# Dividing attention weights behind the mix instead of ahead of it, in a four-layer graph network

## The chip, the cores and the metric

The kernel runs on one core of a Trainium2 chip. The metric is the device time of one execution in microseconds (us). Before the change it is 1585.41 us, the median of three runs (1581.10, 1585.41, 1590.45). The engines are TensorE (PE in the profile; its weight loads are PEld), VectorE (DVE), ScalarE (ACT), GpSimd (POOL) and SyncE (SP), which issues the transfers. Each engine takes its instructions strictly in order.

## The reference

Four layers with a layer norm behind each, for 64 graphs of 128 nodes with 256 features, all in fp32. The change lies in the third layer, masked attention with 8 heads of 32 features:

```python
qkv = (x @ w_qkv).reshape(b, n, 3, H, hd).transpose(2, 0, 3, 1, 4)
q, k, v = (qkv[0], qkv[1], qkv[2])
attn = jnp.einsum('bhnd,bhmd->bhnm', q, k) * scale
attn = jnp.where(attn_mask[None, None] == 0, -jnp.inf, attn)
attn = jax.nn.softmax(attn, axis=-1)
o = jnp.einsum('bhnm,bhmd->bhnd', attn, v).transpose(0, 2, 1, 3).reshape(b, n, d)
o = o @ w_proj + b_proj
...
```

The first two layers are a product with the adjacency matrix and a graph attention. The fourth is a gated unit with three steps; each multiplies by the adjacency matrix, forms the gates r and z and a candidate, and updates the state h.

## The kernel before

**Tiling.** The 64 graphs go through in 16 groups of four (G = 4). A tile holds 128 nodes or 128 features on the partitions. To keep fp32 precision with the faster matmul type, each operand is split into a rounded part (hi) and a remainder (lo), and a product is three matmuls (lines 258 to 260). The hi part is a copy by ScalarE, the lo part a subtraction by VectorE.

**Order.** Five long strings (TENSOR_ORDER, SCALAR_ORDER, VECTOR_ORDER, POOL_ORDER, SYNC_ORDER, lines 40 to 82) give by hand the order of the parts in one repeat. An entry such as m_olo.3+2 means: part m_olo, number 3, of the group that lies 2 ahead. c_ parts belong to the first two layers, m_ parts to the attention, g_ parts to the gated unit; so a repeat works on up to four groups at once, one per layer stage. The function run (line 262) writes out the first repeats, loops over the middle ones, and writes out the last. Semaphores carry every dependence between engines, so an instruction whose input is late holds up all that stands behind it on its engine.

**The attention of one group.** For each graph (block b, 0 to 3) and each half of the heads (k_, 0 or 1; half number n = 2b + k_):
- score (L1033): three matmuls into the PSUM tile MP, one bank per half.
- m_max (p_max, L795 to 808): VectorE adds the mask, finds the row maximum and writes P to SBUF.
- m_exp (p_exp, L540 to 547): ScalarE takes the exponential in place and sums each row into pden.
- m_prd (p_reciprocal, L810 to 813): VectorE inverts the sums, 128x4 values, into prd.
- m_pnorm (p_norm, L436 to 441): GpSimd multiplies P by prd, 128x512 in SBUF.
- m_turn (turn, L1048): TensorE transposes P, four 128x128 blocks, into MP.
- m_ptcopy (L549 to 554): ScalarE copies them to PT.

When both halves are there, m_mix (mix, L1061) multiplies PT with V into bank 0 of MP, 16 small matmuls; the output holds features on partitions. Then m_ohi (L556 to 561) copies it to khi on ScalarE, and m_olo (L815 to 818) subtracts on VectorE into klo; both are halves of k_both in the profile. The projection m_proj (proj, L1070) waits for o_lo of all four blocks, and m_obias (L820 to 826) adds its bias. Layer norms, a residual and the transposes of x3 follow (x3_norm, L834 to 844).

**Around it.** MP has two banks only: the scores of blocks 2 and 3 wait for o_lo of the block two before, and the turn of block 3's first half waits for o_lo of block 2. In VECTOR_ORDER m_olo.0 stands behind g_update.1, m_olo.1 ahead of g_rh.2, m_olo.2 behind g_zsum.3, and the end of the attention reads

```python
m_olo.2+2 g_hlo.2+1 c_stats.2+3 g_update.3+1 m_olo.3+2 c_eluin.1+3 g_alo.4+1 m_obias.0+2 g_hlo.3+1
```

c_eluin (L765 to 773) and c_eluout (L775 to 781) are the activation of the second layer; g_rh (L866) multiplies r and h, g_rlo (L873) is the remainder of that, g_alo (L851) that of the adjacency product. c_enorm (L425) is GpSimd's other division, that of the second layer. On TensorE the end of the attention reads m_mix.3, g_a.4 (eight matmuls of hn with the adjacency matrix, four per half), m_proj.0.

Of the kernel before, what the change touches and what calls it, by code (L numbers as in the profile page):

```python
# [21 lines left out]
B, N, D = 64, 128, 256  # L22
G = 4
NG = B // G
KB = D // 128
H = 8
# [38 lines left out]
    c_ylo.0+3 c_ylo.1+3 g_stats+0 m_qlo.0+2 m_qlo.1+2 c_x1sum.0+3 c_stats.0+3 m_max.0+2 g_rsum.0+1  # L65
    c_x1sum.1+3 c_stats.1+3 m_max.1+2 g_rsum.1+1 g_zsum.0+1 g_rh.0+1 m_max.2+2 g_rh.1+1 m_prd.0+2
    m_prd.1+2 g_rlo.0+1 g_rlo.1+1 m_max.3+2 c_x1lo.0+3 g_zsum.1+1 c_x1lo.1+3 g_update.0+1 g_update.1+1
    m_olo.0+2 g_hlo.0+1 m_prd.2+2 g_hlo.1+1 m_max.4+2 m_max.5+2 g_alo.2+1 m_prd.3+2 g_alo.3+1 c_scores+3
    g_rsum.2+1 g_rsum.3+1 m_prd.4+2 m_prd.5+2 c_erd+3 m_olo.1+2 g_rh.2+1 g_rh.3+1 m_max.6+2 g_rlo.2+1
    m_max.7+2 g_rlo.3+1 c_eluin.0+3 m_prd.6+2 g_zsum.2+1 m_prd.7+2 c_eluout.0+3 g_update.2+1 g_zsum.3+1  # L70
    m_olo.2+2 g_hlo.2+1 c_stats.2+3 g_update.3+1 m_olo.3+2 c_eluin.1+3 g_alo.4+1 m_obias.0+2 g_hlo.3+1
    m_stats.0+2 m_obias.1+2 c_eluout.1+3 g_alo.5+1 m_stats.1+2 c_stats.3+3 g_rsum.4+1 m_x3sum.0+2
    g_rsum.5+1 g_rh.4+1 m_stats.2+2 g_rh.5+1 g_rlo.4+1 m_x3sum.1+2 g_rlo.5+1 m_stats.3+2 g_zsum.4+1
    g_zsum.5+1 m_norm1.0+2 m_norm1.1+2 g_update.4+1 g_update.5+1 m_x2lo.0+3 m_x2lo.1+3 m_h0lo+2 g_res+1
# [11 lines left out]
def gnn_stack(nc, x, adj, adj_t, w0, b0, w1, a_vec, beta, wqkv, wp, bp, gamma, lbeta,  # L86
# [5 lines left out]
    with ctx:  # L92
        def sb(name, shape, dt=F32):
            return ctx.enter_context(nc.sbuf_tensor(name, shape, dt))

        def sem(name):
            return ctx.enter_context(nc.semaphore(name))
# [272 lines left out]
        def _(pool):  # L370
# [64 lines left out]

            def p_norm(g, n):  # L436
                b, k_ = divmod(n, KB)
                pool.wait_ge(sc_rden, scores(g, n) + 1)
                p = P[b % 2][:, block_heads(k_), :]
                pool.tensor_tensor(p, p, prd[b % 2][:, block_heads(k_)].unsqueeze(2).to_broadcast((128, HB, N)),  # L440
                                   ALU.mult).then_inc(sc_norm, 1)

            def residual(g, i):
# [23 lines left out]
        def _(act):  # L467
# [81 lines left out]
            def pt_copy(g, n):  # L549
# [85 lines left out]
            def gate_weights():  # L635
# [19 lines left out]
        def _(dve):  # L655
# [270 lines left out]
        def _(pe):  # L926
# [106 lines left out]
            def score(g, n):  # L1033
                b, k_ = divmod(n, KB)
                if b == 0:
                    pe.wait_ge(q_lo, KB * g + KB)
                if b == 1:
                    pe.wait_ge(sc_max, scores(g, n - KB) + 1)
                if b % 2 == 0:
                    pe.wait_ge(k_spread, 16 * HB * (2 * g + b // 2 + 1))  # L1040
                if b >= 2 and k_ == 0:
                    pe.wait_ge(o_lo, G * g + b - 1)
                if b >= 2 and k_ == 1:
                    pe.wait_ge(pt_copied, scores(g, n - 2 * KB) + 1)
                three(pe, MP[:, k_, :], (fhi[:, k_, b, :], flo[:, k_, b, :]),
                      (kd_hi[:, k_, :, b % 2, :], kd_lo[:, k_, :, b % 2, :]), True, True).then_inc(sc_mm, 1)
# [123 lines left out]
```

## Time and profile before

| What | Value |
|---|---|
| median of three runs | 1585.41 us |
| span of the profiled execution | 1581.0 us |
| TensorE busy | 1438.1 us, 91% |
| VectorE busy | 1300.8 us, 82% |
| ScalarE busy | 1047.0 us, 66% |
| GpSimd busy | 600.8 us, 38% |
| GpSimd's division of the weights (L440) | 128 x 1292 ns = 163.5 us |
| VectorE's reciprocals (L813) | 128 x 164 ns = 18.4 us |
| mean granted clock of TensorE | 0.975 of full speed |

The span runs from the first to the last instruction of one execution; a small time lies around it. An engine's busy share is an average over stages that differ: the first 150 us fill the pipeline, the last 80 us empty it, and between them one repeat looks like the next. Matmuls overlap, so their single durations add up to more than their time on the engine. The timeline and the waits of one repeat say more than the totals.

### The profile page before, as it was taken

The page shows a single profiled execution, that of the slowest core. Times are in us where ns is not written, and L with a number is a line of the kernel's source. Part 1 is how long each engine was busy: PE and PEld are TensorE (multiplying, and loading weights), DVE is VectorE, ACT ScalarE, POOL GpSimd, SP SyncE. Part 2 cuts the span into 40 slices and gives each one's busy share as a digit, 9 for nine tenths or more (in the row PEclk, how much of TensorE's full clock was granted, in tenths as well). Part 3 has the DMA queues.
Part 4 walks back from the last instruction along what each step waited for, and adds up shares of the span by engine and source line. Part 5 has one row for each costly group of instructions (what it writes and reads, how often), then busy time and mean ns, then how long its engine had stood idle before and what let it go on. Part 6 is the DMA issues. An engine that isn't in the chain of part 4 may idle for free.

```text
span 1581.0 us, 28631 instructions
## 1 busy us (share of the span) xinstructions
PE 1438.1 (91%) x8768; PEld 1191.4 (75%) x8768; DVE 1300.8 (82%) x3824; ACT 1047.0 (66%) x2716; POOL 600.8 (38%) x843
## 2 busy tenths in 40 slices
PE   4757999999999999999999999999989999999985
PEld 3546788787777877777877787787778777877764
DVE  4555888989888898988889888898988889897765
ACT  3354858677585866758586675867668586867653
POOL 2243244535334452432435244343623434352400
PEclk8788999999999999999999999999999999999998
DMA  4101011020101102010110201001020110101000
GB/s 143 41 1 27 15 27 28 1 55 1 43 11 27 27 0 54 0 40 13 27 27 0 54 0 41 13 20 34 0 54 0 27 27 1 41 1 41 1 14 14
DMA packets 41257, 39.23 MB, mean 25 GB/s; under 512 B 3776, under 2 KB 41152, under 8 KB 41152
## 3 DMA queue, kind: packets, MB, share of 16 engines
q1 hardware_dynamic: 41152, 38.16, 9.3%
q14 instruction: 79, 0.65, 0.1%
q8 instruction: 26, 0.43, 0.1%
HBM read 12.98 MB, written 8.39 MB: 14 GB/s over the span
## 4 chain that ended last, share of the span: by engine, by line
PE 41%; DVE 32%; issue 13%; ACT 11%; POOL 1%; DVEq 0%; DMA 0%; ACTq 0%; SPq 0%; POOLq 0%
PE MP L258 4%; DVE r_lo L876 4%; PE MP L260 4%; PE MP L259 4%; DVE x L842 3%; PE GP L258 3%; PE GP L959 3%; ACT p L545 3%; PE GP L260 3%; PE GP L259 3%; DVE p L803 3%; PE GQ L258 3%; PE GQ L259 2%; PE GQ L260 2%; DVE rt L870 2%
## 5 line engine op out<-in xcount | busy, mean ns | idle before, releaser
L440 POOL TENSOR_TENSOR p<-p,prd 128x512 f32<-128x512 f32 x128 | 163.5, 1292 | 307.2 <-DVE prd L813 307.2
L545 ACT ACTIVATE p<-p,pnm 128x128 f32<-128x128 f32 x512 | 199.2, 395 | 33.2 <-DVE pnm L807 32.8
L258 PE MATMUL GP<-a_lo,w_hi 128*128 128x512 f32 x384 | 156.3, 407 | 0.0
L260 PE MATMUL GP<-a_hi,w_hi 128*128 128x512 f32 x384 | 151.9, 396 | 0.0
L259 PE MATMUL GP<-a_hi,w_lo 128*128 128x512 f32 x384 | 151.8, 395 | 0.0
L803 DVE CUSTOM_DVE_ANT_0 p<-MP,mask 128x128 f32<-128x128 f32 x512 | 117.8, 285 | 15.6 <-issue 15.6
L389 POOL TENSOR_TENSOR gln_ve<-gln_mv,eps 128x4 f32<-128x4 f32 x16 | 3.2, 203 | 330.9 <-DVE gln_mv L714 330.9
L545 ACT ACTIVATION_READ_ACCUMULATOR p<-p,pnm 128x1 f32 x512 | 98.5, 192 | 0.0
L605 ACT ACTIVATE zt<-zt,bias_z 128x512 f32<-128x512 f32 x96 | 68.9, 717 | 43.6 <-DVE zt L881 43.2
L258 PE MATMUL CP<-w_lo,c_hi 128*128 128x256 f32 (+1 forms) x256 | 77.9, 304 | 19.3 <-DVE c_lo L733 17.8
L860 DVE TENSOR_TENSOR rt<-GP,hu 128x512 f32<-128x512 f32 x96 | 66.3, 690 | 35.3 <-PE GP L260 33.6
L590 ACT ACTIVATE hu<-GQ 128x512 f32<-128x512 f32 x96 | 55.4, 591 | 55.2 <-PE GQ L260 55.2
L876 DVE TENSOR_TENSOR r_lo<-rt,r_hi 128x512 fp32r<-128x512 f32 x96 | 87.3, 922 | 2.7 <-ACT r_hi L600 2.3
L870 DVE SCALAR_TENSOR_TENSOR rt<-rt,ht 128x512 f32<-128x512 f32 x96 | 89.2, 941 | 0.4 <-ACT rt L595 0.4
L258 PE MATMUL GP<-r_lo,u_hi 128*128 128x512 f32 x192 | 78.9, 411 | 11.1 <-DVE r_lo L876 11.0
L612 ACT ACTIVATE hv<-GP,bias_v 128x512 f32<-128x512 f32 x96 | 65.3, 680 | 32.0 <-PE GP L260 31.2
L595 ACT ACTIVATE rt<-rt,bias_r 128x512 f32<-128x512 f32 x96 | 68.6, 714 | 25.3 <-DVE rt L860 25.3
L260 PEld LDWEIGHTS GP<-a_hi,w_hi 128*128 128x128 f32 x384 | 72.1, 188 | 17.0
L259 PEld LDWEIGHTS GP<-a_hi,w_lo 128*128 128x128 f32 x384 | 72.2, 188 | 16.3
L258 PEld LDWEIGHTS GP<-a_lo,w_hi 128*128 128x128 f32 x384 | 72.2, 188 | 16.2 <-DVE a_lo L854 0.4
L258 PE MATMUL GQ<-h_lo,u_hi 128*128 128x512 f32 x192 | 79.4, 413 | 2.3 <-DVE hv L906 1.8
L854 DVE TENSOR_TENSOR a_lo<-GP,a_hi 128x512 fp32r<-128x512 f32 x96 | 64.5, 686 | 20.3 <-ACT a_hi L585 20.2
(198 smaller groups left out, 4895.8 us busy)
## 6 DMA issues: line engine op xcount, KB each, us to landing
kd_both<-k_both SPq DMA_DIRECT2D x128, 128.0 KB, 2.6
xin<-in_x SPq DMA_DIRECT2D x16, 512.0 KB, 3.5
out<-hv SPq DMA_DIRECT2D x16, 512.0 KB, 2.9
p<-in_w SPq DMA_DIRECT2D x2, 256.0 KB, 4.6
p<-in_wqkv SPq DMA_DIRECT2D x2, 256.0 KB, 5.5
pt<-in_w SPq DMA_DIRECT2D x2, 256.0 KB, 3.3
hu<-in_w SPq DMA_DIRECT2D x2, 256.0 KB, 4.4
rt<-in_w SPq DMA_DIRECT2D x2, 256.0 KB, 4.9
```

What stands on the lines that cost most here:

```text
L258: pe.matmul(dst, lhs[0], rhs[1], start=start, stop=False)
L259: pe.matmul(dst, lhs[1], rhs[0], start=False, stop=False)
L260: return pe.matmul(dst, lhs[0], rhs[0], start=False, stop=stop)
L440: pool.tensor_tensor(p, p, prd[b % 2][:, block_heads(k_)].unsqueeze(2).to_broadcast((128, HB, N)), ALU.mult).then_inc(sc_norm, 1)
L545: last = act.activation(p[:, h_, :], p[:, h_, :], ACT.Exp, bias=pnm[b % 2][:, h_:h_ + 1], scale=SCALE, accum_out=pden[b % 2][:, h_:h_ + 1])
L595: act.activation(rt[:, k_, :, :], rt[:, k_, :, :], ACT.Tanh, bias=bias_r[:, k_:k_ + 1], scale=0.5).then_inc(r_tanh, 1)
L605: act.activation(zt[:, k_, :, :], zt[:, k_, :, :], ACT.Tanh, bias=bias_z[:, k_:k_ + 1], scale=0.5).then_inc(z_tanh, 1)
L612: act.activation(hv[:, k_, :, :], feat(GP)[:, k_, :, :], ACT.Tanh, bias=bias_v[:, k_:k_ + 1]).then_inc(hv_tanh, 1)
L803: last = dve.tensor_tensor_reduce(p[:, h_, :], heads(MP)[:, h_, :], mask[:, :], 1.0, LOWEST, ALU.add, ALU.max, pmax[b % 2][:, h_:h_ + 1])
L860: dve.tensor_tensor(rt[:, k_, :, :], feat(GP)[:, k_, :, :], hu[:, k_, :, :], ALU.add).then_inc(r_sum, 1)
L870: dve.scalar_tensor_tensor(out=rt[:, k_, :, :], in0=rt[:, k_, :, :], scalar=1.0, in1=before(n)[:, k_, :, :], op0=ALU.add, op1=ALU.mult).th ...
L876: dve.tensor_tensor(rlo[:, k_, :, :], rt[:, k_, :, :], rhi[:, k_, :, :], ALU.subtract).then_inc(rh_lo, 1)
```

## The change

The division by the row sum moves from ahead of the transposes to behind the mix. GpSimd's p_norm is gone, and the turn waits for the exponential directly. The reciprocal is written 32 times over per head (128x4 heads become 128x128 values). Ahead of each mix TensorE transposes the two halves of it into bank 1 of MP, so that each feature row of the mixed output finds its head's factors. ScalarE copies them to inv (m_inv). VectorE multiplies the mixed output by inv into os (m_oscale). o_hi and o_lo then read os in SBUF and no longer PSUM. The scores and the turn that waited for o_lo now wait for o_scaled. In VectorE's order m_oscale takes the places of m_olo, and each m_olo stands some entries later; on ScalarE each m_inv stands right ahead of its m_ohi.

```diff
 SCALAR_ORDER
-    ... g_hncopy.0+1 m_ohi.0+2 g_hhi.1+1 m_exp.3+2 ...
+    ... g_hncopy.0+1 m_inv.0+2 m_ohi.0+2 g_hhi.1+1 m_exp.3+2 ...
+    ... g_rtanh.2+1 m_inv.1+2 m_ohi.1+2 g_rtanh.3+1 ...
+    ... m_inv.2+2 m_ohi.2+2 g_hhi.2+1 g_ztanh.3+1 g_vtanh.3+1 ... m_inv.3+2 m_ohi.3+2 g_ahi.4+1 g_hhi.3+1 ...
 VECTOR_ORDER
+    g_update.1+1 m_oscale.0+2 g_hlo.0+1 m_prd.2+2 m_olo.0+2 g_hlo.1+1 ...
+    c_erd+3 m_oscale.1+2 g_rh.2+1 g_rh.3+1 m_olo.1+2 m_max.6+2 ...
+    g_zsum.3+1 m_oscale.2+2 g_hlo.2+1 c_stats.2+3 m_olo.2+2 g_update.3+1 m_oscale.3+2 c_eluin.1+3 g_alo.4+1
+    m_olo.3+2 m_obias.0+2 g_hlo.3+1 ...
 POOL_ORDER
-    m_pnorm.0+2 ... m_pnorm.7+2
...
+            def inv_copy(g, b):
+                act.wait_ge(inv_mm, G * g + b + 1)
+                act.activation(inv[:, :, :], MP[:, 1, 0:KB * N].rearrange("p (k n) -> p k n", k=KB),
+                               ACT.Copy).then_inc(inv_copied, 1)
             def o_hi_part(g, b):
-                act.wait_ge(o_mm, G * g + b + 1)
+                act.wait_ge(o_scaled, G * g + b + 1)
...
-                act.activation(khi[:, :, b, :], MP[:, 0, 0:KB * N].rearrange("p (k n) -> p k n", k=KB),
-                               ACT.Copy).then_inc(o_hi, 1)
+                act.activation(khi[:, :, b, :], os[:, :, :], ACT.Copy).then_inc(o_hi, 1)
...
-                dve.reciprocal(prd[b % 2][:, block_heads(k_)], pden[b % 2][:, block_heads(k_)]).then_inc(sc_rden, 1)
+                dve.reciprocal(prd[b % 2][:, block_heads(k_), :],
+                               pden[b % 2][:, block_heads(k_)].unsqueeze(2).to_broadcast((128, HB, HD))).then_inc(sc_rden, 1)
+            def o_scale_part(g, b):
+                dve.wait_ge(o_mm, G * g + b + 1)
+                dve.wait_ge(inv_copied, G * g + b + 1)
...
+                dve.tensor_tensor(os[:, :, :], ps, inv[:, :, :], ALU.mult).then_inc(o_scaled, 1)
             def o_lo_part(g, b):
...
-                dve.tensor_tensor(klo[:, :, b, :], ps, khi[:, :, b, :], ALU.subtract).then_inc(o_lo, 1)
+                dve.tensor_tensor(klo[:, :, b, :], os[:, :, :], khi[:, :, b, :], ALU.subtract).then_inc(o_lo, 1)
...
             def turn(g, n):
-                pe.wait_ge(sc_norm, scores(g, n) + 1)
+                pe.wait_ge(sc_exp, scores(g, n) + 1)
...
-                    pe.wait_ge(o_lo, G * g + b)
+                    pe.wait_ge(o_scaled, G * g + b)
...
             def mix(g, b):
                 pe.wait_ge(pt_copied, scores(g, KB * b + KB))
+                pe.wait_ge(sc_rden, scores(g, KB * b + KB))
+                for k_ in range(KB):
+                    over = prd[b % 2][:, block_heads(k_), :].rearrange("p h d -> p (h d)")
+                    last = pe.transpose(MP[:, 1, k_ * N:k_ * N + N], over, ident[:, :])
+                last.then_inc(inv_mm, 1)
```

## Rows read from the trace of the kernel before

**Rows 1.** Busy time by engine in one repeat; columns: window, length, engines, clock, DMA
```profile
core 0: us, PE busy (x) PEld busy (x) DVE busy (x) ACT busy (x) POOL busy (x), PEclk, DMA share, GB/s
700.22:793.45 93.23, 88.41 (x550) 73.25 (x548) 81.17 (x238) 64.74 (x169) 37.64 (x52) 1.00 0.09 23
```

**Rows 2.** TensorE's waits from 700 to 793.3 us: total, times, longest
```profile
PE CP L258 <- DVE c_lo L733: 1.4, 1, 1.4
PE MP L953 <- DVE x L842: 1.3, 1, 1.3
PE GP L258 <- DVE r_lo L876: 1.0, 1, 1.0
PE MP L953 <- ACT h_hi L578: 0.3, 1, 0.3
PE MP L1058 <- DVE k_both L818: 0.3, 1, 0.3
PE MP L258 <- DVE k_both L818: 0.3, 1, 0.3
```

**Rows 3.** VectorE's timeline: start, length, instruction; four beside GpSimd's divisions, one alone
```profile
713.34 2.90 DVE L876 TENSOR_TENSOR r_lo<-rt,r_hi 128x512 fp32r<-128x512 f32 x2 [0.15 <-ACT r_hi L600]
...
736.25 2.65 DVE L870 SCALAR_TENSOR_TENSOR rt<-rt,ht 128x512 f32<-128x512 f32 x2
...
744.02 1.05 DVE L778 SCALAR_TENSOR_TENSOR hs<-hs,mn 128x512 f32<-128x512 f32 x1
745.11 1.41 DVE L781 SCALAR_TENSOR_TENSOR mn<-hs,x 128x512 f32<-128x512 f32 x1
...
766.77 0.68 DVE L876 TENSOR_TENSOR r_lo<-rt,r_hi 128x512 fp32r<-128x512 f32 x1
```

**Rows 4.** GpSimd's timeline beside them
```profile
713.20 2.49 POOL L440 TENSOR_TENSOR p<-p,prd 128x512 f32<-128x512 f32 x2 [3.50 <-DVE prd L813]
...
735.87 1.04 POOL L427 TENSOR_TENSOR mn<-mn,erd 128x512 f32<-128x512 f32 x1 [5.75 <-DVE erd L763]
736.87 2.93 POOL L440 TENSOR_TENSOR p<-p,prd 128x512 f32<-128x512 f32 x2
743.49 2.49 POOL L440 TENSOR_TENSOR p<-p,prd 128x512 f32<-128x512 f32 x2 [3.69 <-DVE prd L813]
```

**Rows 5.** TensorE's timeline: four transposes, the products behind mix.3, the projection's start
```profile
729.17 0.60 PE L1058 MATMUL MP<-ident,p 128*128 128x128 f32 x4
...
752.18 1.16 PE L959 MATMUL GP<-adjt_s,hn 128*128 128x128 f32 x8
753.61 0.39 PE L258 MATMUL MP<-wp_lo,k_both 128*128 128x256 f32 x1 [0.27 <-DVE k_both L818]
```

**Rows 6.** VectorE's timeline from the last o_lo to the bias sum
```profile
753.14 0.42 DVE L818 TENSOR_TENSOR k_both<-MP,k_both 128x256 fp32r<-128x256 f32 x1
753.48 0.74 DVE L769 SCALAR_TENSOR_TENSOR hs<-hs,beta_s,CP 128x512 f32<-128x512 f32 x1
754.25 0.43 DVE L773 TENSOR_SCALAR mn<-hs 128x512 f32<-128x512 f32 x1
754.59 0.69 DVE L854 TENSOR_TENSOR a_lo<-GP,a_hi 128x512 fp32r<-128x512 f32 x1
755.33 0.69 DVE L825 TENSOR_TENSOR ob<-MP,bp_s 128x512 f32<-128x512 f32 x1
```

**Rows 7.** VectorE's timeline: three narrow reciprocals in a row
```profile
735.50 0.23 DVE L813 RECIPROCAL prd<-pden 128x4 f32<-128x4 f32 x2
735.64 0.15 DVE L763 RECIPROCAL erd<-eden 128x4 f32<-128x4 f32 x1
```

**Rows 8.** ScalarE's timeline: o_hi of block 2 and the copy behind it
```profile
747.06 0.39 ACT L560 ACTIVATE k_both<-MP 128x256 fp32r<-128x256 f32 x1 [0.76 <-PE MP L1066]
748.68 0.63 ACT L617 ACTIVATE h_hi<-ht 128x512 fp32r<-128x512 f32 x1 [1.24 <-DVE ht L894]
```

**Rows 9.** TensorE's timeline while the pipeline fills: a turn that waits for the division
```profile
88.26 0.66 PE L1058 MATMUL MP<-ident,p 128*128 128x128 f32 x4 [1.65 <-POOL p L440]
```

**Rows 10.** Busy time by engine in two stretches while the pipeline fills
```profile
100.00:103.00 3.00, 1.24 (x22) 1.00 (x23) 2.92 (x7) 1.04 (x3) 1.32 (x1) 1.00 0.00 0
103.00:106.00 3.00, 3.00 (x25) 2.04 (x23) 0.20 (x3) 1.19 (x2) 1.19 (x4) 0.53 0.03 5
```

More of the change, by code:

```diff
@@ L65 @@
     c_ylo.0+3 c_ylo.1+3 g_stats+0 m_qlo.0+2 m_qlo.1+2 c_x1sum.0+3 c_stats.0+3 m_max.0+2 g_rsum.0+1
[L66 to L74, printed above, removed]
@@ L75 @@
-    m_klo.0+3 m_klo.1+3 g_alo.0+2 g_alo.1+2
+    c_x1sum.1+3 c_stats.1+3 m_max.1+2 g_rsum.1+1 g_zsum.0+1 g_rh.0+1 m_max.2+2 g_rh.1+1 m_prd.0+2 m_prd.1+2
+    g_rlo.0+1 g_rlo.1+1 m_max.3+2 c_x1lo.0+3 g_zsum.1+1 c_x1lo.1+3 g_update.0+1 g_update.1+1 m_oscale.0+2
+    g_hlo.0+1 m_prd.2+2 m_olo.0+2 g_hlo.1+1 m_max.4+2 m_max.5+2 g_alo.2+1 m_prd.3+2 g_alo.3+1 c_scores+3
+    g_rsum.2+1 g_rsum.3+1 m_prd.4+2 m_prd.5+2 c_erd+3 m_oscale.1+2 g_rh.2+1 g_rh.3+1 m_olo.1+2 m_max.6+2
+    g_rlo.2+1 m_max.7+2 g_rlo.3+1 c_eluin.0+3 m_prd.6+2 g_zsum.2+1 m_prd.7+2 c_eluout.0+3 g_update.2+1
@@ L76 @@
+    g_zsum.3+1 m_oscale.2+2 g_hlo.2+1 c_stats.2+3 m_olo.2+2 g_update.3+1 m_oscale.3+2 c_eluin.1+3 g_alo.4+1
+    m_olo.3+2 m_obias.0+2 g_hlo.3+1 m_stats.0+2 m_obias.1+2 c_eluout.1+3 g_alo.5+1 m_stats.1+2 c_stats.3+3
+    g_rsum.4+1 m_x3sum.0+2 g_rsum.5+1 g_rh.4+1 m_stats.2+2 g_rh.5+1 g_rlo.4+1 m_x3sum.1+2 g_rlo.5+1
+    m_stats.3+2 g_zsum.4+1 g_zsum.5+1 m_norm1.0+2 m_norm1.1+2 g_update.4+1 g_update.5+1 m_x2lo.0+3
+    m_x2lo.1+3 m_h0lo+2 g_res+1 m_klo.0+3 m_klo.1+3 g_alo.0+2 g_alo.1+2
 """
 POOL_ORDER = """
-    c_xb+3 g_rstd+0 m_x2b+2 m_keep+1 c_rstd.0+3 c_rstd.1+3 m_pnorm.0+2 m_pnorm.1+2 m_pnorm.2+2 m_pnorm.3+2
@@ L79 @@
-    c_enorm+3 m_pnorm.4+2 m_pnorm.5+2 m_pnorm.6+2 m_pnorm.7+2 c_rstd.2+3 m_residual.0+2 m_rstd.0+2
+    c_xb+3 g_rstd+0 m_x2b+2 m_keep+1 c_rstd.0+3 c_rstd.1+3     c_enorm+3 c_rstd.2+3 m_residual.0+2 m_rstd.0+2
     m_residual.1+2 m_gamma.0+2 m_rstd.1+2 c_rstd.3+3 m_gamma.1+2 m_rstd.2+2 m_rstd.3+2
@@ L142, in gnn_stack @@
         PT = [sb(f"pt{i}", [128, H, N]) for i in range(2)]
-        pmax, pnm, pden, prd = ([sb(f"{n}{i}", [128, H]) for i in range(2)] for n in ("pmax", "pnm", "pden", "prd"))
+        pmax, pnm, pden = ([sb(f"{n}{i}", [128, H]) for i in range(2)] for n in ("pmax", "pnm", "pden"))
+        prd = [sb(f"prd{i}", [128, H, HD]) for i in range(2)]
+        inv = sb("inv", [128, KB, N])
+        os = sb("os", [128, KB, N])
         ob = sb("ob", [128, G, D])
@@ L211, in gnn_stack @@
         q_mm, q_hi, q_lo = sem("q_mm"), sem("q_hi"), sem("q_lo")
-        sc_mm, sc_max, sc_nm, sc_exp, sc_rden, sc_norm = (sem(n) for n in ("sc_mm", "sc_max", "sc_nm", "sc_exp", "sc_rden", "sc_norm"))
+        sc_mm, sc_max, sc_nm, sc_exp, sc_rden = (sem(n) for n in ("sc_mm", "sc_max", "sc_nm", "sc_exp", "sc_rden"))
         pt_mm, pt_copied = sem("pt_mm"), sem("pt_copied")
-        o_mm, o_hi, o_lo = sem("o_mm"), sem("o_hi"), sem("o_lo")
+        inv_mm, inv_copied = sem("inv_mm"), sem("inv_copied")
+        o_mm, o_scaled, o_hi, o_lo = sem("o_mm"), sem("o_scaled"), sem("o_hi"), sem("o_lo")
         proj_mm, o_biased, on_scaled, res_sum, x3p = (sem(n) for n in ("proj_mm", "o_biased", "on_scaled", "res_sum", "x3p"))
@@ L434, in x2b_part @@
                                    ALU.add).then_inc(x2b_done, 1)
[L436 to L441, printed above, removed]
             def residual(g, i):
@@ L460, in keep_x3 @@
                                    ALU.mult).then_inc(x3_copied, 1)
-            run(POOL_ORDER, {"c_xb": xb, "c_rstd": c_rstd_part, "c_enorm": e_norm_part, "m_x2b": x2b_part, "m_pnorm": p_norm,
+            run(POOL_ORDER, {"c_xb": xb, "c_rstd": c_rstd_part, "c_enorm": e_norm_part, "m_x2b": x2b_part,
                              "m_rstd": m_rstd_part, "m_residual": residual, "m_gamma": times_gamma, "m_keep": keep_x3,
@@ L812, in p_reciprocal @@
                 dve.wait_ge(sc_exp, scores(g, n) + 1)
-                dve.reciprocal(prd[b % 2][:, block_heads(k_)], pden[b % 2][:, block_heads(k_)]).then_inc(sc_rden, 1)
+                dve.reciprocal(prd[b % 2][:, block_heads(k_), :],
[3 more added lines that the diff above has]
+                dve.wait_ge(inv_copied, G * g + b + 1)
+                if b or later(g):
+                    dve.wait_ge(o_lo, G * g + b)
+                ps = MP[:, 0, 0:KB * N].rearrange("p (k n) -> p k n", k=KB)
+                dve.tensor_tensor(os[:, :, :], ps, inv[:, :, :], ALU.mult).then_inc(o_scaled, 1)
             def o_lo_part(g, b):
                 dve.wait_ge(o_hi, G * g + b + 1)
-                ps = MP[:, 0, 0:KB * N].rearrange("p (k n) -> p k n", k=KB)
-                dve.tensor_tensor(klo[:, :, b, :], ps, khi[:, :, b, :], ALU.subtract).then_inc(o_lo, 1)
+                dve.tensor_tensor(klo[:, :, b, :], os[:, :, :], khi[:, :, b, :], ALU.subtract).then_inc(o_lo, 1)
             def o_bias(g, i):
@@ L1041, in score @@
                 if b >= 2 and k_ == 0:
-                    pe.wait_ge(o_lo, G * g + b - 1)
+                    pe.wait_ge(o_scaled, G * g + b - 1)
                 if b >= 2 and k_ == 1:
                     pe.wait_ge(pt_copied, scores(g, n - 2 * KB) + 1)
+                    pe.wait_ge(inv_copied, G * g + b - 1)
                 three(pe, MP[:, k_, :], (fhi[:, k_, b, :], flo[:, k_, b, :]),
```

12 lines of the change are left out of this document (6 added, 6 removed).

## Prediction

> **What bounds the kernel now.** I read four views, in this order. The windows cut one repeat of the main loop out of the span: TensorE is busy 88.41 of 93.23 us, VectorE 81.17, ScalarE 64.74, GpSimd 37.64, at full granted clock [rows 1]. So TensorE sets the pace and has under 5 us to lose per group of four graphs. TensorE's waits in that repeat name the gaps [rows 2]: 1.4, 1.3 and 0.3 us at places that this change doesn't touch (c_lo, x3, h_hi), 1.0 for r_lo, 0.3 for k_both ahead of the turn of block 3, 0.3 for k_both ahead of the projection. No row says that TensorE waits for GpSimd's division: in the steady part the division is hidden. It has an indirect price, which the timelines of VectorE and GpSimd show together. While GpSimd divides from 713.20 to 715.69, VectorE's two r_lo, with both operands in SBUF, take 2.90 us; one such instruction alone takes 0.68 [rows 3, 4]. The same happens at 736.25 (two in 2.65) and at 744.02 and 745.11 (1.05 and 1.41). The surplus is 2.90 - 1.36 = 1.54, 2.65 - 1.36 = 1.29 and 2.46 - 1.36 = 1.10, together 3.9 us per group. The first is the cause of the 1.0 us that TensorE waits for r_lo.
>
> The Trainium skill (SBUF — State Buffer, Who interferes with whom) says that a VectorE instruction with two SBUF inputs and a GpSimd instruction that reads SBUF shut each other out, and that the later one waits for the whole of the other. By that rule alone the change would be a gain; the trace agrees on the conflict [rows 3, 4], and the sum below shows why it isn't enough.
>
> **The change, part by part.** I follow one group, on the clock of the repeat from 700 to 793 us.
>
> GpSimd loses eight divisions per group. Nothing waits for them but the turns, so the gain lies in the three VectorE stretches.
>
> TensorE gets two transposes ahead of each mix. Four like them span 0.60 us end to end [rows 5], so two cost at most 0.30; marginally, as in a full pipeline, about 0.1 each. I take 0.22: 4 x 0.22 = 0.9 us per group, on the engine that sets the pace, bounds 0.5 to 1.2.
>
> VectorE's reciprocal grows from 128x4 to 128x128. The trace shows no wide one. Two narrow ones and a third start within 0.14 us [rows 7], 0.07 each. Floor: no more than now, 0. Ceiling: 0.6 each, that of a four times wider two-operand instruction (0.68) [rows 3]. I take 0.13, since 128 elements at the step of the 128x256 instruction (0.42 for 256) [rows 6] come to 0.2, and 0.07 is there now.
>
> The Trainium skill (VectorE: DVE Perf Modes, First, the fixed hardware budget) says that the reciprocal is an iterative divide with a repeat count of 8. Were that eight passes per element, one would cost by estimate some 1.1 us, from that page's 0.96 GHz, and the four in the stretch below some 55 us in all. The narrow rows show no sign of it, but four elements are too few to rule it out.
>
> The scaling (o_scale) takes the place of the old o_lo, 128x256 with one PSUM operand: 0.42 for 0.42, nothing gained or lost. The new o_lo comes on top, four per group, 0.42 long and about 0.34 from start to start; bounds 0.34 to 0.85, the upper one if GpSimd gets in its way as it does in [rows 3], since both its operands are now in SBUF. ScalarE gets a copy of the reciprocals, 0.39 each [rows 8], and o_hi now waits for o_scale. ScalarE has time, but its queue is in order: behind o_hi.1 stands the tanh of r, behind o_hi.2 stand h_hi, the tanh of z and the tanh of the candidate, behind o_hi.3 stands a_hi.
>
> Waits: the turn of block 3 and the scores of blocks 2 and 3 wait for o_scale, which stands where o_lo stood, so they lose nothing. The projection still waits for all four o_lo. And o_lo.3 now stands behind c_eluin.1 and g_alo.4 in VectorE's order. That is the place that decides.
>
> Now the sum, up to the start of the projection, which is at 753.61 today, 0.05 us behind the end of o_lo.3 at 753.56 [rows 5, 6].
> - TensorE starts the run of matmuls behind r_lo 0.95 earlier and gives 0.22 back at mix.0: VectorE's stretch from the r sums of step two starts 0.73 earlier.
> - Reciprocals 4 to 7 lie in that stretch: + 4 x 0.13 = 0.5.
> - The r x h pair loses two divisions, but GpSimd's other division (mn, 1.04 us at 735.87) [rows 4] stays and still meets the first; the tanh for the second now stands behind o_hi.1. Of 1.29 I count 0.45 (bounds 0 and 1.29).
> - The elu pair loses its whole surplus: -1.1.
> - o_lo.1 and o_lo.2 come on top: +0.7.
> - h_lo.2 must wait for h_hi.2, which stands behind o_hi.2, which waits for o_scale.2: 0.39 + 0.63 [rows 8] and hand-overs, +1.1 (bounds 0 and 1.2).
> - Together -0.73 + 0.5 - 0.45 - 1.1 + 0.7 + 1.1 = 0: o_scale.3 ends about where o_lo.3 ends now, 753.6.
> - Behind it come c_eluin.1 (753.48 to 754.59, 1.1), g_alo.4 (0.7 with its end) and o_lo.3 (0.4) [rows 6]: +2.1 net of overlaps.
>
> So the projection starts 2.1 us later than today. TensorE can't pass it, being in order: what it has ahead (mix.3, the four adjacency products at 752.18) ends near 753, and a gap of about 2.5 us opens where 0.27 stands now. The 0.9 us of added transposes lie inside this, not on top. Today c_eluin.1 and g_alo.4 run while TensorE does the projection, and the bias sum starts at 755.33 right behind both [rows 6]; after the change VectorE has nothing to do in that time, so all that follows up to x3 shifts by the same 2.1.
>
> Groups 1 to 14 have this full pattern: 14 x 2.1 = 29 us. Group 0 runs before the pipeline is full, and there TensorE does wait for the division (1.65 us at 88.26) [rows 9] and for copies behind it: I count -1.5. Group 15 has no c_eluin.1 beside it: 0.7 + 0.4 against the 0.95 gained, 0. Sum +28 us on the profiled span of 1581.0, 1609. The span lies at the lowest of the three runs (1581.1), their median 4.4 above it; on the median the same sum gives 1613.
>
> **Rivals.**
> Faster: the end of the surplus outweighs all. If VectorE reaches o_lo.3 before TensorE has finished the products of 752.18, the projection waits for nothing, and what is left is -0.95 - 0.28 - 0.27 + 0.9 = -0.6 per group, 9 us in all: 1576. With part of VectorE's time passed on as well, down to 1565. For it speak 3.9 us of surplus; against it, that only the 1.29 and the 1.10 lie ahead of the projection in the same run, and VectorE gets 8 x 0.13 + 4 x 0.34 = 2.4 new microseconds. It decides from the point at which VectorE runs 2.3 us earlier than I count.
>
> About the same: the ScalarE queue holds VectorE up less than I take (0 in place of 1.1) and the r x h pair gains all 1.29: 2.1 - 1.1 - 0.8 = +0.2 per group, 1588.
>
> Clock: the new gap lets the granted clock fall. After a stretch in which TensorE was busy 1.24 of 3 us, the next three microseconds ran at 0.53 of full speed, that is mostly at the lower of the two levels, 1.2 instead of 2.4 GHz [rows 10]. A gap of 2.5 us is more than the 1.4 that occur today at full clock [rows 1, 2]. At half clock some 3 us of work cost 1.5 more; in every group that is +21, 1634; it need not be in every one.
>
> Slow reciprocal: at a row's ceiling of 0.6 in place of 0.13 the four in the stretch add 1.9 per group, +26, 1639. The narrow rows, at 0.07 a step, speak for a cheap one.
>
> That the change doesn't do what it says can only mean that the stretched VectorE pairs aren't due to the division; then 0.73, 0.45 and 1.1 fall away, the projection starts 4.4 later, 1585 + 62 = 1647. [rows 3] and [rows 4] coincide too well for that.
>
> **How the numbers follow.** Chances: forecast 0.55, clock 0.10, slow reciprocal 0.08, no relief 0.03, same 0.11, faster 0.13. The time is the forecast's, 1613. The low bounds of its terms together give 1588, the ceiling of the reciprocal alone 1639. The range runs from 1583 to 1643: it takes in the forecast, the clock and most of "same", and leaves out faster and the slow ends. This measurement can tell about 0.5%, 8 us, from no change. Faster 0.13, same 0.11, slower 0.76.
>
> **What would show it.** Right: the r_lo pair in about 1.3 us and TensorE's wait of 1.0 for it gone; the elu pair at 0.7 each; a wide reciprocal near 0.3; TensorE's wait for the last o_lo ahead of the projection grown from 0.3 to about 2.3 us per group; a repeat of about 95.3 us in place of 93.23. Wrong: the projection's wait stays near 0.3 (then it's the faster rival), reciprocals near 1 us, half clock in the steady windows, or a new wait elsewhere, above all of TensorE for the copies of the turned weights behind the ScalarE stall at o_hi.2.

## The result, and the profile after

| | before | after |
|---|---|---|
| median on the same chip | 1587.55 us (1581.1 to 1590.45) | 1635.97 us (1633.07 to 1638.54) |
| ratio, 95% interval | | 1.0312, 1.0282 to 1.0343 |
| span of the profiled execution | 1581.0 us | 1631.3 us |

The change makes the kernel 3.1% slower. The direction was forecast, and the time lies within the range (1583 to 1643), but the loss is 48 us where 28 were forecast.

The first view of the kernel after is that of VectorE's groups of instructions. Columns: instruction, shape and count, busy us in all and mean ns of one, idle time ahead of it.

```profile
L813 DVE RECIPROCAL prd<-pden 128x128 f32<-128x128 f32 x128 | 116.5, 931 | 0.0
L823 DVE TENSOR_TENSOR os<-MP,inv 128x256 f32<-128x256 f32 x64 | 26.3, 410 | 6.5 <-PE MP L1081 6.4
L827 DVE TENSOR_TENSOR k_both<-os,k_both 128x256 fp32r<-128x256 f32 x64 | 25.3, 396 | 0.5 <-ACT k_both L561 0.5
```

A reciprocal takes 931 ns where the narrow one took 164. The scaling and the new o_lo cost 0.41 and 0.40, as assumed. VectorE's timeline, at the three stretches of [rows 3] and at the end of [rows 6] (start, length, instruction, wait ahead of it):

```profile
1020.23 1.76 DVE L813 RECIPROCAL prd<-pden 128x128 f32<-128x128 f32 x2
1021.90 1.22 DVE L885 TENSOR_TENSOR r_lo<-rt,r_hi 128x512 fp32r<-128x512 f32 x2
...
1042.56 1.75 DVE L813 RECIPROCAL prd<-pden 128x128 f32<-128x128 f32 x2
...
1044.58 2.04 DVE L879 SCALAR_TENSOR_TENSOR rt<-rt,ht 128x512 f32<-128x512 f32 x2
...
1053.56 0.63 DVE L778 SCALAR_TENSOR_TENSOR hs<-hs,mn 128x512 f32<-128x512 f32 x1
1054.22 0.69 DVE L781 SCALAR_TENSOR_TENSOR mn<-hs,x 128x512 f32<-128x512 f32 x1
...
1058.98 0.69 DVE L909 TENSOR_TENSOR h_lo<-ht,h_hi 128x512 fp32r<-128x512 f32 x1 [1.00 <-ACT h_hi L617]
...
1062.97 0.41 DVE L823 TENSOR_TENSOR os<-MP,inv 128x256 f32<-128x256 f32 x1
1063.31 0.73 DVE L769 SCALAR_TENSOR_TENSOR hs<-hs,beta_s,CP 128x512 f32<-128x512 f32 x1
1064.07 0.43 DVE L773 TENSOR_SCALAR mn<-hs 128x512 f32<-128x512 f32 x1
1064.42 0.68 DVE L863 TENSOR_TENSOR a_lo<-GP,a_hi 128x512 fp32r<-128x512 f32 x1
1065.02 0.41 DVE L827 TENSOR_TENSOR k_both<-os,k_both 128x256 fp32r<-128x256 f32 x1
```

The surplus of the three stretches is gone or smaller: 1.22 us in place of 2.90, 2.04 in place of 2.65, 0.63 and 0.69 in place of 1.05 and 1.41. In their place stand the reciprocals, 1.75 us a pair, that is 0.86 from start to start. And o_lo.3 ends 2.05 us behind the end of o_scale.3. TensorE's waits in the same repeat (972 to 1067.3 us; in all, times, longest), where [rows 2] showed those of before:

```profile
PE MP L261 <- DVE k_both L827: 2.2, 1, 2.2
PE MP L1076 <- ACT pt L550: 2.1, 2, 1.2
PE MP L962 <- DVE x L851: 1.2, 1, 1.2
PE MP L261 <- DVE os L823: 0.4, 1, 0.4
PE MP L962 <- ACT h_hi L578: 0.3, 1, 0.3
```

The wait for r_lo is gone. The projection waits 2.2 us for o_lo.3, as forecast 2.3. New, and not in the forecast's sum, are 2.1 us ahead of two mixes for ScalarE's copies of the turned weights. Busy time by engine in two repeats, in the columns of [rows 1]:

```profile
876.07:972.18 96.11, 89.88 (x558) 75.41 (x557) 83.74 (x241) 65.89 (x173) 27.08 (x44) 0.98 0.09 22
972.18:1067.20 95.02, 88.77 (x558) 74.33 (x557) 83.77 (x242) 65.89 (x173) 27.24 (x44) 1.00 0.09 22
```

Repeats alternate between 95.0 us at full granted clock and 96.1 at 0.98. The windows around the projection of the longer one show where the clock falls:

```profile
968.00:970.00 2.00, 0.78 (x3) 0.78 (x4) 1.17 (x3) 0.57 (x2) 0.00 (x0) 0.74 0.00 0
970.00:972.00 2.00, 2.00 (x12) 2.00 (x11) 0.00 (x0) 0.00 (x0) 0.00 (x0) 0.50 0.00 0
972.00:974.00 2.00, 2.00 (x17) 2.00 (x16) 1.81 (x4) 1.21 (x3) 1.04 (x1) 0.91 0.00 0
```

TensorE stood idle for most of 968 to 970; the clock was at 0.50, the lower level of 1.2 GHz, in the next two microseconds, and back at full speed soon after.

Last, a gain that nobody forecast. VectorE's waits, over the whole span, show at the loop's first instruction, in the kernel before:

```profile
DVE c_lo L733 <- issue: 46.2, 10, 4.7
```

and its timeline there, in the repeat of [rows 1]:

```profile
790.35 1.29 DVE L733 TENSOR_TENSOR c_lo<-CP,c_hi 128x512 fp32r<-128x512 f32 x2 [4.57 <-issue]
```

Behind each of the ten jumps back of the loop VectorE stood 4.6 us without anything to wait for that the profile shows. After, the same place has an ordinary wait:

```profile
1004.12 1.29 DVE L733 TENSOR_TENSOR c_lo<-CP,c_hi 128x512 fp32r<-128x512 f32 x2 [1.40 <-ACT c_hi L476]
```

Only the ten repeats of before that follow a jump have this stall; the groups that are written out ahead of and behind the loop don't. By the starts of the bias sum, a group takes 93.2 to 93.3 us inside before's loop and 90.2 to 90.3 outside. So an undisturbed group of before takes 90.3, and one of after 95.0: the change really costs 4.7 us per group (5.8 in those at the lower clock), and the vanished stall hides 3 of them in ten groups.

### The profile page after: what moved, and what is told of

Same layout as the page of the kernel before. It is cut to its first block, busy times and chain, and to the rows that moved or that the text cites. A ratio compares the mean times of both kernels' runs of the same rounds, so it can differ in the third digit from the quotient of the medians.

```text
span 1631.3 us, 28943 instructions
## 1 busy us (share of the span) xinstructions
PE 1455.5 (89%) x8896; PEld 1215.0 (74%) x8896; DVE 1353.3 (83%) x3888; ACT 1065.8 (65%) x2780; POOL 435.2 (27%) x715
## 4 chain that ended last, share of the span: by engine, by line
PE 55%; DVE 28%; ACT 8%; issue 7%; POOL 1%; DMA 0%; DVEq 0%; SPq 0%; ACTq 0%; POOLq 0%
PE MP L261 6%; PE MP L263 5%; PE MP L262 5%; PE GP L261 4%; PE GP L263 4%; PE GP L262 4%; PE GQ L261 3%; PE GQ L262 3%; PE GQ L263 3%; DVE x L851 3%; DVE prd L813 3%; PE GP L968 3%; DVE rt L879 2%; PE CP L261 2%; DVE r_lo L885 2%
## 5 line engine op out<-in xcount | busy, mean ns | idle before, releaser
L430 POOL TENSOR_TENSOR mn<-mn,erd 128x512 f32<-128x512 f32 x16 | 16.7, 1042 | 418.0 <-DVE erd L763 418.0
L813 DVE RECIPROCAL prd<-pden 128x128 f32<-128x128 f32 x128 | 116.5, 931 | 0.0
L605 ACT ACTIVATE zt<-zt,bias_z 128x512 f32<-128x512 f32 x96 | 68.7, 715 | 54.4 <-DVE zt L890 54.4
L392 POOL TENSOR_TENSOR cln_ve<-cln_mv,eps 128x2 f32<-128x2 f32 x64 | 13.6, 213 | 294.5 <-DVE cln_mv L714 294.5
L561 ACT ACTIVATE k_both<-os 128x256 fp32r<-128x256 f32 x64 | 26.7, 417 | 89.5 <-DVE os L823 89.5
L443 POOL TENSOR_TENSOR x2b<-ob,x2b 128x512 f32<-128x512 f32 x32 | 46.9, 1466 | 142.9 <-DVE ob L834 142.9
L879 DVE SCALAR_TENSOR_TENSOR rt<-rt,ht 128x512 f32<-128x512 f32 x96 | 79.6, 841 | 0.9 <-ACT rt L595 0.9
```

Of the source, the lines that this page charges most:

```text
L605: act.activation(zt[:, k_, :, :], zt[:, k_, :, :], ACT.Tanh, bias=bias_z[:, k_:k_ + 1], scale=0.5).then_inc(z_tanh, 1)
L813: dve.reciprocal(prd[b % 2][:, block_heads(k_), :], pden[b % 2][:, block_heads(k_)].unsqueeze(2).to_broadcast((128, HB, HD))).then_inc(sc_ ...
L879: dve.scalar_tensor_tensor(out=rt[:, k_, :, :], in0=rt[:, k_, :, :], scalar=1.0, in1=before(n)[:, k_, :, :], op0=ALU.add, op1=ALU.mult).th ...
```

## Experiments

Theory A: the loss per group is (1) four or so of the eight wide reciprocals in the stretch of VectorE's queue that sets the end, and (2) o_lo.3 behind c_eluin.1 and g_alo.4; the half clock follows from (2); VectorE's stall at the jump depends on where its code lies. Rivals: ScalarE's queue, in which o_hi waits for o_scale (89.5 us in all), sets the time (B); TensorE's added transposes do (C); the clock has nothing to do with the gap (D); the stall belonged to the division (E).

### Narrow reciprocals

GpSimd, whose divisions are gone, spreads the narrow reciprocals ahead of the transpose.

```diff
-                dve.reciprocal(prd[b % 2][:, block_heads(k_), :], pden[...].unsqueeze(2).to_broadcast((128, HB, HD)))
+                dve.reciprocal(prd[b % 2][:, block_heads(k_)], pden[b % 2][:, block_heads(k_)])
+            def p_widen(g, n):
+                pool.wait_ge(sc_rden, scores(g, n) + 1)
+                pool.tensor_tensor(wide[b % 2][:, block_heads(k_), :], one[:, :].unsqueeze(2).to_broadcast((128, HB, HD)),
+                                   prd[b % 2][:, block_heads(k_)].unsqueeze(2).to_broadcast((128, HB, HD)), ALU.mult)
-                    over = prd[b % 2][:, block_heads(k_), :] ...
+                    over = wide[b % 2][:, block_heads(k_), :] ...
```

> The changed kernel with one part undone: VectorE takes the reciprocal of 128x4 elements again, and GpSimd, which has lost its normalisation, spreads it to 128x128 in front of the transpose. Theory A (what the change costs is VectorE's time: eight wide reciprocals of 0.93 us per group, about four of them, 3 us, in the stretch of VectorE's queue that sets the end, and o_lo.3 behind two other items): a reciprocal takes 0.15 to 0.25 us again, the repeat falls from 95.0 to about 92 us, and the time from 1636 to about 1590 (1580 to 1600); up to 30 us more if the stall of VectorE at the loop's jump (4.57 us per repeat in the kernel before) comes back. Rival B (ScalarE's queue, where o_hi now waits for o_scale and holds the copies behind it, sets the time): 1636 within 8 us, and TensorE's waits of 2.1 us for pt stay. Rival C (the two added transposes per node on TensorE cost it): 1636 within 5 us.

Measured: 1597.01 us, ratio to the kernel before 1.0088 (1.0069 to 1.0107). The groups of VectorE, its reciprocals among them:

```profile
L822 DVE RECIPROCAL prd<-pden 128x4 f32<-128x4 f32 x128 | 18.4, 164 | 1.6 <-ACT p L550 1.6
```

Most repeats take 92.4 to 92.9 us: 2.5 less than 95.0, a little less than the 3 expected. TensorE's waits over the whole span, first the kernel after, then this one:

```profile
PE MP L261 <- DVE k_both L827: 35.0, 16, 2.2
PE MP L1076 <- ACT pt L550: 34.9, 31, 2.6
```

```profile
PE MP L263 <- DVE k_both L835: 35.0, 16, 2.2
...
PE MP L1084 <- ACT pt L559: 14.7, 17, 2.6
```

Rivals B and C fall as the main cause: both transposes and ScalarE's order are unchanged here. The wait for the copies, which looked like ScalarE's, drops by 20 us when VectorE's reciprocals shrink. ScalarE was held by VectorE: its waits for VectorE's sums of z, which stand ahead of the copies in its order, fall from 54.4 us in 32 times to 43.2 in 17. The wait for o_lo.3 stays at 2.2, as it should, and about every fourth repeat is still 1.3 to 1.6 us longer. The 2.5 us are a net figure, since the spreading on GpSimd may cost VectorE something that the kernel after doesn't pay.

### o_lo.3 directly behind o_scale.3

```diff
 VECTOR_ORDER
-    m_oscale.3+2 c_eluin.1+3 g_alo.4+1 m_olo.3+2 m_obias.0+2
+    m_oscale.3+2 m_olo.3+2 c_eluin.1+3 g_alo.4+1 m_obias.0+2
```

> The changed kernel with o_lo.3 moved in VectorE's order to directly behind o_scale.3, ahead of c_eluin.1 and g_alo.4. Theory A: the projection's wait for k_both falls from 2.2 us to about 0.6 to 1.0 (o_lo.3 can't start before ScalarE's o_hi of 0.4 us, so VectorE stands for that), the repeat falls by about 1.2 us to 94, the granted clock is 1.00 in every repeat, so that the alternate repeats lose their extra 1.1 us as well: 1636 - 16 x 1.2 - 6 = about 1611 (1603 to 1620). Rival B (ScalarE's queue sets the time): 1636 within 5 us, the wait goes over to another one of TensorE. Rival D (the gap of 2.2 us has no part in the half clock of every second repeat): repeats still alternate by 1.1 us.

Measured: 1605.32 us, ratio 1.0133 (1.0116 to 1.0150). VectorE's timeline at the end of the attention:

```profile
1048.99 0.42 DVE L823 TENSOR_TENSOR os<-MP,inv 128x256 f32<-128x256 f32 x1
1049.89 0.42 DVE L827 TENSOR_TENSOR k_both<-os,k_both 128x256 fp32r<-128x256 f32 x1 [0.48 <-ACT k_both L561]
```

and TensorE's:

```profile
1050.37 0.39 PE L261 MATMUL MP<-wp_lo,k_both 128*128 128x256 f32 x1 [1.09 <-DVE k_both L827]
```

Busy time by engine in two repeats in a row:

```profile
770.93:864.68 93.75, 88.64 (x558) 74.20 (x557) 83.81 (x242) 65.85 (x173) 27.06 (x44) 1.00 0.09 22
864.68:958.37 93.69, 88.59 (x558) 74.13 (x557) 83.81 (x241) 65.85 (x173) 27.03 (x44) 1.00 0.09 22
```

Even though VectorE stands idle 0.48 us for ScalarE's o_hi, the projection waits 1.1 us less, and no repeat falls to the lower clock: 93.7 in each, against 95.0 and 96.1. Rivals B and D fall. The gap alone doesn't set the clock, though. Just ahead of it TensorE also waits for the copies at the last mix: with 1.17 there and a gap of 2.23 the clock fell in every second repeat, with 0.62 and 2.23 (narrow reciprocals) in about every fourth, with 1.17 and 1.09 (here) in none.

### Both

> Both edits together: narrow reciprocal spread by GpSimd, and o_lo.3 directly behind o_scale.3. Theory A: the gains add, 1636 - 46 - 25 = about 1565 (1555 to 1580), faster than the kernel before (1587) as long as VectorE's stall at the loop's jump stays away, about 1595 if it comes back. Rival B: not below 1620.

Measured: 1572.49 us, ratio 0.9917 (0.9898 to 0.9937). Repeats take 91.4 us, without alternation:

```profile
751.50:842.95 91.45, 88.12 (x558) 74.58 (x557) 79.13 (x241) 65.94 (x173) 31.99 (x52) 1.00 0.09 23
842.95:934.37 91.42, 88.08 (x558) 74.53 (x557) 79.12 (x242) 65.92 (x173) 31.97 (x52) 1.00 0.09 23
```

The two gains nearly add (2.5 and 1.3 singly, 3.6 together). That this version beats the kernel before, by 0.8%, isn't the scheme's merit: 91.4 is still 1.1 more than before's 90.3 without the stall.

### The kernel before without the division

```diff
 POOL_ORDER
-    m_pnorm.0+2 ... m_pnorm.7+2
             def turn(g, n):
-                pe.wait_ge(sc_norm, scores(g, n) + 1)
+                pe.wait_ge(sc_exp, scores(g, n) + 1)
```

> The kernel before without the division: GpSimd's product with the reciprocal is left out, and the turn waits for the exponential itself, so the output lacks the division; VectorE's instructions are those of the kernel before. It prices what the change can gain at most. Theory A (relief of VectorE's slow rows beside GpSimd, about 2.3 us per group): 1587 - 16 x 2.3 = about 1550 (1540 to 1565), and the stall of 4.57 us at VectorE's jump stays in each of the 10 loop repeats, because VectorE's code is unchanged. Rival E (that stall came from GpSimd's work beside it, so the change itself takes it away): the stall is gone, and the time about 30 us less, 1520. Rival F (the relief is hidden, another wait takes its place): 1580 to 1590.

Measured: 1550.59 us, ratio 0.9787 (0.9770 to 0.9803). First VectorE's waits, then two windows, one repeat outside the loop and one inside:

```profile
DVE c_lo L733 <- issue: 46.1, 10, 4.7
```

```profile
290.97:379.28 88.31, 86.75 (x550) 73.61 (x549) 76.92 (x238) 64.79 (x169) 27.50 (x44) 1.00 0.10 25
741.04:831.49 90.45, 87.34 (x550) 73.52 (x549) 77.97 (x238) 64.68 (x169) 27.40 (x44) 1.00 0.09 24
```

The relief from GpSimd's divisions is real: 2.0 us per group outside the loop (90.3 to 88.3), 2.8 inside. The stall stays to the tenth of a microsecond, with GpSimd's work gone and VectorE's code unchanged. Rivals E and F fall. The distance from 88.3 to the 91.4 of the run before, 3.1 us, is what the detour behind the mix costs when the reciprocals are cheap and o_lo.3 stands well: by the windows, TensorE is busy 1.4 more (88.12 against 86.75, the transposes among it) and idle 1.8 more (3.33 against 1.56). Some of that may be the spreading on GpSimd, which the change itself doesn't have; no run separated these.

### Where VectorE's code lies

N one-column memsets go into VectorE's program, behind the remainder of the first weight and ahead of all its other work: 48, 16, 256, 128 and 240 of them in the kernel before, and 215 in the changed kernel. The 16 and 48 write a new tile, filler; the others write ob, which isn't in use yet. Where the loop begins and how long it is, is counted in instructions of VectorE's compiled code.

```diff
             rest(0, WEIGHTS[0:1])
+            for i in range(48):
+                dve.memset(filler[:, i:i + 1], 0.0)
```

> The kernel before, with 48 one-column memsets ahead of everything that VectorE computes, so that its loop stands 48 instructions later in its code (it begins at instruction 841 of VectorE's code in the kernel before, at 865 in the changed kernel, and is 316 and 324 long); nothing else is changed. Theory A (VectorE's stall of 4.57 us at each jump back is a matter of where the loop's code lies, and the changed kernel lost it only because its code is 24 instructions further on): the stall is gone in all 10 loop repeats, they fall from 93.3 to 90.3 us, the packets of the instruction queue fall from 79 to about 29, and the time to 1585 - 30 + 3 for the memsets = about 1557 (1550 to 1562). Rival E (the stall belongs to the division or to what stands beside it): 1585 to 1590, 79 packets.

> The same with 16 memsets. Theory A says that the stall is there in every loop repeat or in none: 1586 or about 1556, nothing between; it brackets the place between 16 and 24 instructions or below 16.

> The changed kernel with 215 one-column memsets ahead of VectorE's first work. Theory A: a loop of 324 instructions whose beginning is moved on by 215 lies badly again, as that of the kernel before did: c_lo is held by 4.5 us without a releaser at each jump, each of the 10 loop repeats is about 3 us longer (95.5 to 98.6) while those outside the loop stay at 95 to 96, the instruction queue takes about 79 packets again, and the time is 1636 + 30 + up to 13 for the memsets = 1660 to 1680. Rival E: repeats stay at 95 to 96, only the memsets are paid, 1636 to 1649.

> The kernel before with 256 one-column memsets ahead of VectorE's work (its loop begins at instruction 1097 in place of 841). Of the placements seen, 841 (loop of 316) stalls at the jump and takes 79 packets of code; 857, 865 and 889 don't stall and take 28 to 30; 1080 (the changed kernel, loop of 324) takes 80 and doesn't stall. Theory A2 (code comes in blocks whose borders repeat every 256 instructions, or a divisor of it, and the stall is a matter of where the loop lies between them): the stall of 4.57 us is there again in all 10 loop repeats, 79 packets, 1584 + up to 15 for the memsets. Rival H (no such period): no stall, and about 1556 + up to 15.

> The same with 128 memsets (the loop begins at 969). By theory A2 with borders every 128 instructions the stall and the 79 packets are there again; with borders every 256 instructions neither is, and the loop repeats take 90.3 us.

> The same with 240 memsets: the loop begins at 1081, where the loop of the changed kernel with 215 memsets began (1080), which fetched its code in every repeat and showed no stall. If the place alone decides, this one takes about 79 packets and has no stall: loop repeats of 90.3 us. If the stall needs the code of the kernel before (its 316 instructions, or the wait for c_hi being shorter than the fetch), it stalls: 93.3 us.

| kernel | loop begins at | stall at the jump | packets of code | loop repeat, us | time, us |
|---|---|---|---|---|---|
| before | 841 | 10 x 4.6 | 79 | 93.3 | 1584 to 1588 |
| before + 16 | 857 | none | 30 | 90.5 | 1560.23 |
| before + 48 | 889 | none | 29 | 90.4 | 1555.47 |
| before + 128 | 969 | 10 x 4.6 | 81 | 93.3 | 1585.49 |
| before + 240 | 1081 | none | 80 | 90.4 | 1559.23 |
| before + 256 | 1097 | 10 x 4.6 | 81 | 93.3 | 1588.63 |
| after | 865 | none | 28 | 95.0, 96.1 | 1635.97 |
| after + 215 | 1080 | none | 80 | 94.8 to 96.3 | 1635.13 |

In the kernel before, place decides the stall, and it returns with a shift of 128 and of 256 instructions. One of 16 takes it away and so does one of 240, 16 short of 256. The changed kernel stalls in neither of its two places. That its 24 further instructions are what took the stall away is read from the kernel before, which has none at 857 and 889, on both sides of 865. With 48 memsets more, which compute nothing, the kernel before is 1.8% faster (ratio 0.9824, 0.9795 to 0.9854), the fastest kernel here that does the whole computation. The rows for 48 and for 128 in VectorE's timeline:

```profile
772.98 1.29 DVE L736 TENSOR_TENSOR c_lo<-CP,c_hi 128x512 fp32r<-128x512 f32 x2 [1.43 <-ACT c_hi L481]
```

```profile
697.02 1.29 DVE L735 TENSOR_TENSOR c_lo<-CP,c_hi 128x512 fp32r<-128x512 f32 x2 [4.64 <-issue]
```

Theory A missed one run. The changed kernel with 215 was to stall and didn't, though its code is fetched in each repeat again: the queue of instructions moves 80 packets, some 5 per repeat more than the 28 without. The row of its profile's page:

```profile
q14 instruction: 80, 0.66, 0.1%
```

The kernel before with 240, whose loop begins one instruction further on, does the same. So the fetching alone costs nothing in these two (90.4 us per repeat with it at 1081, 90.4 without it at 889). Of the eight places measured, only 841, 969 and 1097 stall, which are 128 apart.

The packets' times in the traces show what differs. In the 5 us ahead of c_lo (785.35 to 790.35 in before, 686.35 to 691.35 in before + 240) two packets of 8 KB start where the loop stalls, and one where it doesn't. With two, the register instruction at the loop's head (L282) runs at 787.28 and c_lo only at 790.35, 1.7 us behind the start of the second packet. With one, they run at 691.22 and 691.35, and the wait of 1.65 us ahead of c_lo is little more than the 1.43 which c_lo of before + 48 waits for c_hi without any fetching. So the stall is two packets in turn, where the loop's head is the last of one and c_lo stands in the next. If packets of 128 instructions begin just behind 841 and every 128 from there, all eight places fit: a loop that lies in three of them (857, 865, 889) isn't fetched again, one that lies in four is, and of those only 841, 969 and 1097 have the border between their head and c_lo. This is worked out from the eight; no run was placed to test it.

The Trainium skill (Runtime: NRT & Kernel Launch, Instruction fetch mechanics) says that code is fetched in blocks of 256 instructions, that an engine other than TensorE holds two of them, and that a branch taken to a block which isn't held stalls until it is there. The stall at the jump agrees with the last of these. The size doesn't agree as far as these runs show: the stall comes back with a shift of 128 instructions, and 80 packets of 0.66 MB are about 8 KB each, so the period is half of such a block. And a loop whose code is fetched in every repeat needn't lose time by it.

### The price of a reciprocal

```diff
-                dve.reciprocal(prd[b % 2][:, block_heads(k_)], pden[b % 2][:, block_heads(k_)])
+                dve.reciprocal(prd[b % 2][:, block_heads(k_), :],
+                               pden[b % 2][:, block_heads(k_)].unsqueeze(2).to_broadcast((128, HB, 16)))
```

> The kernel before with one part of the change alone, at half its size: the reciprocal writes 128x64 elements instead of 128x4 (each repeated 16 times), and GpSimd's division reads one column of them. Theory A (a reciprocal costs by the element, 0.164 us at 4 and 0.931 at 128, so 6.2 ns each): 0.164 + 60 x 0.0062 = 0.535 us; about four of the eight per group lie in the stretch that sets the end, so a repeat grows by 4 x 0.37 = 1.5 us at most, and the time from 1585 to about 1605 (1597 to 1610). Rival G (the length hides behind other waits as far as it is below a bound, so half the width costs nothing): 0.535 us each, and a time of 1585 to 1590.

Measured: 1605.48 us, ratio 1.0129 (1.0103 to 1.0156). From VectorE's groups:

```profile
L814 DVE RECIPROCAL prd<-pden 128x64 f32<-128x64 f32 x128 | 65.4, 532 | 0.3 <-ACT p L546 0.2
```

164, 532 and 931 ns for 4, 64 and 128 elements lie on a line: 6.1 and 6.2 ns per element. A loop repeat grows by 1.45 us (93.29 to 94.74), four reciprocals' worth of 0.37, as theory A has it; the other half of the eight doesn't show. That the four are those of the stretch that sets the end is argued from VectorE's order, no run separates them. Rival G falls: half the width isn't hidden.

## Why the prediction was right in its direction and short in its size

What a full group costs in us, by the runs: 90.3 before, undisturbed; -2.0 with GpSimd's divisions gone; +3.1 for the detour; +1.1 for o_lo.3 behind two others (92.5 against 91.4); +2.5 for wide reciprocals; 95.0 after.

1. That GpSimd's division costs VectorE time in three stretches: right, and the size too. The terms came to 0.73 + 0.45 + 1.1 = 2.3; measured 2.0. The pairs themselves, of which the forecast gave 1.54, 1.29 and 1.10 as surplus, lost 1.68, 0.61 (0.45 counted) and 1.14. The Trainium skill (SBUF — State Buffer, Who interferes with whom) says that a VectorE instruction with two SBUF inputs contends with a GpSimd instruction that reads SBUF; the trace agrees, with 1.22 us for the r_lo pair where the division is gone.
2. The step that failed is the reciprocal's: "I take 0.13, since 128 elements at the step of the 128x256 instruction come to 0.2". Measured from the lengths, a wide one costs 0.931 - 0.164 = 0.77 more. That is above the ceiling of 0.6 too. The size was taken from a product's rate per element and the ceiling from a row of another operation; the narrow reciprocals, 0.07 from start to start, hold four elements each, 25 ns of work at 6.2, and couldn't tell. The four in the stretch were to add 0.5 us; widening the reciprocals adds 2.5. So the rival of a slow reciprocal, given a chance of 0.08, is what came true, beyond its own ceiling. That the time, 1636, lies next to its 1639 is luck: the sum of that rival holds neither the stall nor the clock. The Trainium skill (VectorE: DVE Perf Modes, First, the fixed hardware budget) gives the reciprocal a repeat count of 8, from which the prediction worked out some 1.1 us as an estimate. That was nearer than my rows; the measured 0.931 us and 6.2 ns per element decide.
3. The late o_lo.3: the mechanism was right, with a wait of 2.2 us for 2.3 forecast. Its removal gives back 1.1 to 1.3 of it, since o_lo.3 must wait for ScalarE's o_hi in any place. The terms of the detour and of this (0.7 + 1.1 + 2.1 = 3.9) stand against 3.1 + 1.1 = 4.2 measured; no run prices them one by one. h_lo.2 does wait for h_hi, 1.00. The transposes were sized low: from the start of a pair to that of its mix is mostly 0.31 to 0.37 us, 1.2 to 1.5 per group, where 0.9 was forecast to lie inside the gap and 1.2 at most.
4. The waits of two mixes for ScalarE's copies, 2.1 us per group, were named only as a sign of error. The narrow reciprocals take most of them away (34.9 us in all against 14.7), so they are mostly another face of step 2.
5. The clock: given a chance of 0.10 as a rival, it came true in every second repeat, 1.1 us each, on top of the forecast and not in place of it.
6. The stall at the jump wasn't seen as something the change could move, though the trace of before showed it: ten waits without a releaser, and groups outside the loop that are 3 us shorter. TensorE's 1.4 us for c_lo in [rows 2] is part of its shadow; I put it among the places that this change doesn't touch. It gave back 10 x 3.0 = 30 us.

The sum, by the starts of the bias sum: 14 x (95.02 - 90.25) = 67 us, -30 for the stall, +7 for the half clock in six repeats (1.1 each), +1.5 in group 0 (where -1.5 was forecast) and +5 in group 15 (0 forecast) make 50, the difference of the two spans (50.3). That the forecast's 28 missed by 20 us and not by 50 is luck: two errors of about 30 us, the reciprocal (14 x 2.0) and the stall, had opposite signs.

## What to carry to other kernels

Price an operation by its own rate per element: a row with few elements shows only its fixed part, and the rate of another operation is no ceiling for it. To spread a value over a tile, compute it narrow and spread it with a cheap operation, on an engine that has time. Before costing a change to a loop, compare its repeats with the same work outside it: a wait without a releaser at the jump can go or come with a few instructions anywhere ahead, and then any edit seems to gain or lose what isn't its own; a shift by idle instructions shows which.

## What was unexpected of the hardware

- VectorE's reciprocal costs 6.2 ns per element and partition (931 ns for 128), where a product of 256 elements takes 410 ns.
- VectorE's stall of 4.6 us at a loop's jump depends on the place of its code: it was there with the loop at 841, 969 and 1097 instructions and at none of the five other places. Two kernels that fetched the code in each repeat (80 packets) had no stall: there VectorE waits for one packet ahead of c_lo, not for two.
- A gap of 2.2 us on TensorE brought the lower clock in every second repeat of the changed kernel and in about every fourth of the one with narrow reciprocals, which waits less just ahead of the gap. The next repeat, with the same gap, ran at full clock. Why it alternates wasn't settled.
